# Moving the weights' subtraction of the first attention step from VectorE to GpSimd

## The chip, the cores and the metric

The kernel runs on 1 core of one Trainium2 chip. The metric is the device time of one execution in microseconds (us).

## The reference, cut to what matters

A graph layer is run on a graph of N = 1354 nodes with 512 features each. Its attention runs in two steps; each step picks, for each row, the largest probabilities until their sum reaches 0.9, drops the others and uses the rest as weights:

```python
h = relu(layernorm(x)); R = rownorm(adj + eye)
Z = 0; Xf = Xa = h
for s in range(2):
    logits = (Xa @ W1) @ W2 @ (Xa @ W3).T
    keep = top-p mask of softmax(logits) with p = 0.9
    A = softmax(where(keep, logits, -inf))
    Xf = R @ Xf
    Xa = A @ Xa
    Z = Z + Xf @ U1[s] + Xa @ U2[s]
x = x + layernorm(h + Z) * gamma + beta
# then a second layer: x + 1e-8 * sum-normalised adj @ (adj-normalised product of relu(layernorm(x)))
```

## The kernel before, in words

The 1354 rows are cut into NT = 11 tiles of 128 rows (the last has 74). A tile of exponentials of the logits, `Et(i)`, has 128 x 1354 elements of float32 and stays in SBUF for the whole attention step. Matrix products are made in three passes over a high and a low part of each operand, so each tile that TensorE consumes has its high part written by ScalarE (`..._high_part`) and its low part by VectorE (`..._low_part`).

The code is one hand-written program for each engine, in the order in which the engine runs it; engines wait for one another with named semaphores. After a search for each row's threshold, the first attention step (s = 0) does for each tile i:

- `choose(0, i)` (L1225, VectorE): writes the elements of the tile that are to be dropped into a slot `xs(i)` (two slots, i % 2), makes one round of eight (`round_of_eight`, L1212: MAX8, scan, compare, MATCH_REPLACE8) that takes the eight largest dropped ones back, and sets a flag for each row that is still short (L1243, `flags_made`). From i = 2 on it first waits for `weights_made`, since the slot must be free (L1230).
- `join_flags(i)` (L607, GpSimd): waits for `flags_made` and joins the 128 flags to one with a PARTITION_ALL_REDUCE (L610, `flags_joined`).
- `weigh(0, i)` (L1249, VectorE): waits for `flags_joined`, loads the joined flag into a register (L1253), skips the further rounds if it is zero, takes the reciprocal of the row's sum (L1275) and subtracts: `Et(i) - xs(i)` into `Et(i)` (L1276, `weights_made`).
- `panel_of_weights(11 + i)` (L1599, TensorE): waits for `weights_made` and turns the tile into PSUM with 11 transposes (L1543). ScalarE and VectorE write the panel's high and low part (L794, L1074).
- `graph_product` (L1547, 33 matrix products, L1562): the weights times the features. ScalarE scales the product (L808, after `weights_made`), TensorE turns it (L1473), and `project` (L1477, 24 products, L1486) makes queries and keys for the next step.

VectorE's loop of the step stands at L1309: in turn i it runs `weigh(0, i+2)`, `qk_low_part(i-2)`, `choose(0, i+3)`, `t_low_part(22+i-1)` (the low part of the turned product, which `project(i-1)` waits for) and `panel_low_part(11+i+1)`. TensorE's loop stands at L1634: in turn i it runs `panel_of_weights(11+i+1)`, the turn of product i-1, graph product i and `project(i-1)`. After the last turn come the logits of the second step (L1531).

In the second step (s = 1) `weigh` ends with the reciprocal, which raises `taken` (L1279), and GpSimd subtracts in `weights(i)` (L612, L615) with a wait for `taken`. GpSimd's program is one list: eleven `join_flags` for s = 0 (L650), then for s = 1 `join_flags` and `weights` in turn (L652), mixed with other small work from L656 on.

Of the kernel before, what the change touches and what calls it, by code (L numbers as in the profile page):

```python
# [33 lines left out]
ALU = mybir.AluOpType  # L34
# [14 lines left out]
AHEAD = 2  # L49
# [7 lines left out]
def gnn_kernel(nc, x, adj, w1, w2, w3, u1_0, u1_1, u2_0, u2_1, gamma, beta, out):  # L57
    N, D = x.shape
    NT = -(-N // P)
# [28 lines left out]
    with ctx:  # L88
# [62 lines left out]
        def Et(i):  # L151
            return E[0:rows(i), i * N:(i + 1) * N]
# [64 lines left out]
        def xs(i, pad=False):  # L217
            o = (i % 2) * (N + 8)
            return X[0:rows(i), o:o + N + (8 if pad else 0)]
# [85 lines left out]
        weights_made = sem("weights_made")  # L305
# [27 lines left out]
        taken = sem("taken")  # L333
# [5 lines left out]
        def uses(i):  # L339
            return i // 2 + 1  # L340
# [247 lines left out]
        @block.gpsimd  # L588
        def _(pool):
            nc.gpsimd.memset(draft_ident, 0.0).then_inc(ident_zeroed, 1)  # L590
            pool.wait_ge(ident_zeroed, 1)
            nc.gpsimd.affine_select(out=draft_ident, in_=draft_ident, compare_op=ALU.not_equal, fill=1.0, base=0,
                                    pattern=[[-1, P]], channel_multiplier=1).then_inc(ident_made, 1)
            for i in range(NT):

                pool.wait_ge(h_high, i + 1)
                nc.gpsimd.tensor_tensor(nat(XA, 1, i), xh(i), nat(XA, 0, i).bitcast(F32),
                                        ALU.subtract).then_inc(h_low, 1)
            own = [0]

            def link(ins):

                own[0] += 1
                ins.then_inc(pool_own, 1)
                pool.wait_ge(pool_own, own[0])

            def join_flags(m):  # L607

                pool.wait_ge(flags_made, m + 1)
                nc.gpsimd.partition_all_reduce(flag[:, 1:2], flag[:, 0:1], P, RMAX).then_inc(flags_joined, 1)  # L610

            def weights(i):  # L612

                pool.wait_ge(taken, i + 1)
                nc.gpsimd.tensor_tensor(Et(i), Et(i), xs(i), ALU.subtract).then_inc(weights_made, 1)  # L615

            def x1_tile(i):

                R = rows(i)
                pool.wait_ge(y_normed, i + 1)  # L620
                if i == 0:
                    pool.wait_ge(gb_loaded, 32)
                pool.wait_ge(xin_loaded[i % 2], 16 * uses(i))
                y = stg(i % 2, i)
                link(nc.gpsimd.tensor_tensor(y, y, AR[0:R, 0:D], ALU.mult))
                link(nc.gpsimd.tensor_tensor(y, y, AR[0:R, D:2 * D], ALU.add))
                nc.gpsimd.tensor_tensor(stg(2 + i % 2, i), stg(2 + i % 2, i), y, ALU.add).then_inc(x1_made, 1)

            def w_low_part(i):
                o = (2 + i % 2) * D  # L630
                pool.wait_ge(w_high, i + 1)
                nc.gpsimd.tensor_tensor(nat(XA, 1, i), AR[0:rows(i), o:o + D], nat(XA, 0, i).bitcast(F32),
                                        ALU.subtract).then_inc(w_low, 1)

            def scales(t):


                pool.wait_ge(reciprocals_made, t)
                link(nc.gpsimd.tensor_tensor(temp_pair, scale_pair, scale_pair, ALU.mult))
                link(nc.gpsimd.tensor_tensor(temp_pair, temp_pair, variances, ALU.mult))  # L640
                link(nc.gpsimd.tensor_scalar(temp_pair, temp_pair, -0.5, 1.5, ALU.mult, ALU.add))
                link(nc.gpsimd.tensor_tensor(scale_pair, scale_pair, temp_pair, ALU.mult))
                i = t - 2
                if 0 <= i < NT:
                    R = rows(i)
                    link(nc.gpsimd.tensor_tensor(scale_pair[0:R, 1:2], scale_pair[0:R, 1:2], dinv[0:R, i:i + 1], ALU.mult))
                link(nc.gpsimd.tensor_tensor(shift_pair, means, scale_pair, ALU.mult))
                nc.gpsimd.tensor_scalar(shift_pair, shift_pair, -1.0, None, ALU.mult).then_inc(scales_made, 1)

            for m in range(NT):  # L650
                join_flags(m)
            for i in range(AHEAD + 2):  # L652
                join_flags(NT + i)
                if i <= AHEAD:
                    weights(i)
            for i in range(NT + 3):  # L656
                if 1 <= i - 1 <= NT + 1:
                    scales(i - 1)
                if i + 1 + AHEAD < NT:
                    weights(i + 1 + AHEAD)  # L660
                if 0 <= i - 2 < NT:
                    x1_tile(i - 2)
                if i + 2 + AHEAD < NT:
                    join_flags(NT + i + 2 + AHEAD)
                if 0 <= i - 3 < NT:
                    w_low_part(i - 3)
# [291 lines left out]
        def _(dve):  # L958
            own = [0]

            def link(ins):

                own[0] += 1
                ins.then_inc(dve_own, 1)
                dve.wait_ge(dve_own, own[0])
# [283 lines left out]
            def weigh(s, i):  # L1249

                R = rows(i)
                dve.wait_ge(flags_joined, NT * s + i + 1)
                short = dve.value_load(flag[0:1, 1:2].bitcast(I32), min_val=0, max_val=2 ** 30)  # L1253
                with dve.If(short > 0):
                    with dve.Fori(0, MORE_ROUNDS):
                        round_of_eight(i, drained)

                    nc.vector.memset(turn[:, :], 0.0)
                    dve.drain()
                    nc.vector.tensor_tensor(turn[0:R, 0:1], cum[0:R, 0:1], T[0:R, i:i + 1], ALU.is_lt)  # L1260
                    dve.drain()
                    nc.vector.transpose(turned_flags[:, :], turn[:, :])
                    dve.drain()
                    nc.vector.tensor_reduce(small[:, 1:2], turned_flags[:, :], AX.X, ALU.max)
                    dve.drain()
                    counts = [dve.value_load(small[q:q + 1, 1:2].bitcast(I32), min_val=0, max_val=2 ** 30)
                              for q in range(0, P, 32)]
                    for q in range(4):
                        with dve.If(counts[q] > 0):
                            with dve.Fori(0, ALL_ROUNDS):  # L1270
                                round_of_eight(i, drained)
                            dve.drain()
                        dve.drain()
                if s == 0:
                    link(nc.vector.reciprocal(rD[0:R, i:i + 1], rD[0:R, i:i + 1]))  # L1275
                    nc.vector.tensor_tensor(Et(i), Et(i), xs(i), ALU.subtract).then_inc(weights_made, 1)  # L1276
                else:

                    nc.vector.reciprocal(rD[0:R, i:i + 1], rD[0:R, i:i + 1]).then_inc(taken, 1)  # L1279


            row_scale(0)
# [81 lines left out]
            def statistics(t):  # L1364

                i = t - 2
                if 0 <= i < NT:
                    R = rows(i)
                    dve.wait_ge(x1_made, i + 1)
                    link(nc.vector.bn_stats(x1_bn[0:R, :], stg(2 + i % 2, i)))  # L1370
                i = t - 1
                if 0 <= i < NT:
                    R = rows(i)
                    dve.wait_ge(product_made, 2 * NT + i + 1)
                    dve.wait_ge(part_loaded[i % 2], 16 * (total(i % 2) + uses(i)))
                    dve.wait_ge(taken, i + 1)
                    nc.vector.scalar_tensor_tensor(out=stg(i % 2, i), in0=ACC[i % 2][0:R, :], scalar=rD[0:R, i:i + 1],  # L1377
                                                   in1=stg(i % 2, i), op0=ALU.mult, op1=ALU.add).then_inc(product_read, 1)
                    dve.wait_ge(product_read, 2 * NT + i + 1)
                    link(nc.vector.bn_stats(y_bn[0:R, :], stg(i % 2, i)))  # L1380
                    nc.vector.bn_aggr(y_mean_var[0:R, :], y_bn[0:R, :])
                i = t - 2
                if 0 <= i < NT:
                    R = rows(i)
                    nc.vector.bn_aggr(x1_mean_var[0:R, :], x1_bn[0:R, :])
                if t >= 2:

                    dve.wait_ge(scales_made, t - 1)
                dve.drain()
                nc.vector.tensor_copy(means, mean_vars[:, :, 0])  # L1390
                nc.vector.tensor_scalar(variances, mean_vars[:, :, 1], LN_EPS, None, ALU.add).then_inc(var_made, 1)
# [377 lines left out]
```

## Time and profile before

| what | value |
|---|---|
| runs of the kernel before | 1076.24, 1076.52, 1077.02 us (median 1076.52) |
| span of the profiled execution, first to last instruction | 1071.2 us |
| busy: TensorE (PE), VectorE (DVE), ScalarE (ACT), GpSimd (POOL) | 853.1, 672.9, 306.8, 130.8 us |
| first attention step, from the first joined flag to the logits of the second step | 264.06 to 427.20 us |
| mean granted TensorE clock | 0.893 of full speed |

The profile is of one execution. It states the span of that execution and no time of its own beyond it; the median of the runs is 5.3 us longer than the span, which is what lies ahead of the first and behind the last instruction. PE is TensorE's matrix products and PEld its weight loads; a name ending in q is an engine's sequencer, such as POOLq. An "issue" behind an idle time means that nothing in the profile shows what the engine waited for. A clock of 1.00 is TensorE's level of 2.4 GHz, 0.50 that of 1.2 GHz.

### The profile page before, as it was taken

What the parts mean: (1) busy time and instruction counts of PE and PEld (TensorE: products, weight loads), DVE (VectorE), ACT (ScalarE), POOL (GpSimd) and SP (SyncE); (2) the same over time, 40 slices, a digit from 0 to 9 for tenths busy, and PEclk for the clock granted to TensorE, in tenths of its full rate; (3) what the DMA queues carried; (4) which work ended last, traced back from release to release, by engine and by line L of the source; (5) the groups of instructions that cost most, each with busy time, mean ns of one, the idle gap of its engine ahead of it and who ended that gap; (6) DMA issues with size and microseconds to landing.
All of it is one profiled execution on the core that took longest, in us unless ns stands there. A gap on an engine that the chain in (4) does not pass through costs nothing.

```text
span 1071.2 us, 10611 instructions
## 1 busy us (share of the span) xinstructions
PE 853.1 (80%) x3868; PEld 683.8 (64%) x3868; DVE 672.9 (63%) x1215; ACT 306.8 (29%) x441; POOL 130.8 (12%) x177
## 2 busy tenths in 40 slices
PE   3767999997799998689689874664444958999997
PEld 2656888775588886467477753553333737887885
DVE  6467988987988831757789978787662343442010
ACT  5554223121212222546677300001211323221000
POOL 2300000000000000000000022134444571000000
PEclk9978999999889997779889986887766888999999
DMA  8805554441111111836555531001111517433774
GB/s 286 274 4 199 200 219 175 187 193 60 47 45 40 40 60 46 285 93 187 159 217 219 197 124 45 1 21 30 31 38 35 178 41 212 137 102 140 260 250 152
DMA packets 63787, 140.09 MB, mean 131 GB/s; under 512 B 6496, under 2 KB 31300, under 8 KB 59492
## 3 DMA queue, kind: packets, MB, share of 16 engines
q1 hardware_dynamic: 63716, 139.26, 38.0%
q8 instruction: 31, 0.51, 0.2%
q14 instruction: 40, 0.33, 0.1%
HBM read 92.43 MB, written 46.80 MB: 130 GB/s over the span
## 4 chain that ended last, share of the span: by engine, by line
PE 40%; DVE 26%; issue 11%; ACT 8%; POOL 7%; DMA 7%; SPq 1%; DVEq 0%; POOLq 0%; ACTq 0%
PE ACC L1562 22%; PE BIG L1671 5%; DVE X L1141 5%; PE ACC L1486 3%; PE ACC L1580 3%; DVE cand L1215 3%; DVE X L1223 2%; ACT X L865 2%; DMA PAN<-panels_d 2%; PE BIG L1543 2%; DMA out_dram<-STG 2%; DVE state L1059 2%; PE BIG L1531 2%; DMA E<-in_adj_dram 2%; PE BIG L1504 2%
## 5 line engine op out<-in xcount | busy, mean ns | idle before, releaser
L1562 PE MATMUL ACC<-XA,PAN 128*128 128x512 f32 (+3 forms) x1452 | 352.3, 401 | 5.9 <-issue 5.7
L1562 PEld LDWEIGHTS ACC<-XA,PAN 128*128 128x128 f32 (+3 forms) x1452 | 274.7, 190 | 74.2 <-issue 7.2
L1562 PE MATMUL ACC<-XB,PAN 128*128 128x512 f32 (+3 forms) x726 | 189.7, 426 | 96.4 <-DVE STG L1377 77.3
L1562 PEld LDWEIGHTS ACC<-XB,PAN 128*128 128x128 f32 (+3 forms) x726 | 147.5, 205 | 136.2 <-issue 82.1
L1141 DVE SCALAR_TENSOR_TENSOR X<-E,state 128x1354 bf16<-128x1354 f32 (+1 forms) x104 | 163.8, 1624 | 0.2
L610 POOL PARTITION_ALL_REDUCE flag<-flag x22 | 8.0, 364 | 624.8 <-DVE flag L1243 562.1
L865 ACT ACTIVATE X<-E,state 128x1354 bf16<-128x1354 f32 (+1 forms) x56 | 79.1, 1414 | 14.7 <-DVE state L1195 14.7
L1074 DVE TENSOR_TENSOR PAN<-BIG,PAN 128x1408 fp32r<-128x1408 f32 x33 | 53.5, 1621 | 25.9 <-ACT PAN L794 25.5
L1671 PE MATMUL BIG<-PAN,TR 128*128 128x512 f32 (+1 forms) x264 | 64.9, 408 | 3.8 <-ACT E L755 3.3
L1671 PEld LDWEIGHTS BIG<-PAN,TR 128*128 128x128 f32 (+1 forms) x264 | 50.2, 191 | 18.6 <-issue 3.7
L808 ACT ACTIVATE STG<-ACC,state 128x512 f32<-128x512 f32 (+1 forms) x22 | 15.2, 689 | 158.5 <-issue 104.3
L1531 PE MATMUL BIG<-XB,Q 128*128 128x512 f32 (+1 forms) x132 | 43.2, 487 | 20.5 <-ACT E L755 17.6
L1448 DVE TENSOR_TENSOR STG<-ACC,STG 128x512 f32<-128x512 f32 (+1 forms) x11 | 7.6, 691 | 74.7 <-PE ACC L1562 74.7
L1554 PE MATMUL ACC<-XA,ident_r 128*128 128x512 f32 (+1 forms) x66 | 25.1, 463 | 36.8 <-DMA PAN<-panels_d 12.7
L1543 PE MATMUL BIG<-ident_r,E 128*128 128x128 f32 (+3 forms) x363 | 46.3, 279 | 9.4 <-DVE E L1276 5.8
L1215 DVE MAX8 cand<-X 128x8 f32<-128x1354 f32 (+1 forms) x33 | 51.9, 1571 | 1.1
L794 ACT CAST PAN<-BIG 128x1408 fp32r<-128x1408 f32 x33 | 43.8, 1329 | 27.9 <-PE BIG L1543 27.9
L1531 PEld LDWEIGHTS BIG<-XB,Q 128*128 128x128 f32 (+1 forms) x132 | 31.3, 253 | 32.0 <-issue 22.6
L1223 DVE MATCH_REPLACE8 X<-take,X 128x1362 f32<-128x1362 f32 (+1 forms) x33 | 51.5, 1561 | 0.0
L1543 PEld LDWEIGHTS BIG<-ident_r,E 128*128 128x128 f32 (+3 forms) x363 | 40.6, 144 | 14.6 <-DVE E L1276 6.9
L1059 DVE TENSOR_REDUCE state<-BIG 128x1 f32<-128x1354 f32 (+1 forms) x22 | 34.3, 1566 | 19.4 <-PE BIG L1531 19.2
L755 ACT ACTIVATE E<-BIG,state 128x1354 f32<-128x1354 f32 (+1 forms) x22 | 30.6, 1390 | 29.1 <-DVE state L1059 29.1
(174 smaller groups left out, 936.6 us busy)
## 6 DMA issues: line engine op xcount, KB each, us to landing
PAN<-panels_d SPq DMA_DIRECT2D x22, 1408.0 KB, 6.3
panels_d<-PAN SPq DMA_DIRECT2D x11, 1408.0 KB, 5.6
AR<-in_adj_dram SPq DMA_DIRECT2D x10, 677.0 KB, 6.6
E<-in_adj_dram SPq DMA_DIRECT2D x10, 677.0 KB
E<-in_adj_dram SPq DMA_DIRECT2D x10, 640.0 KB
ht_d<-XB SPq DMA_DIRECT2D x22, 256.0 KB, 3.6
XB<-ht_d SPq DMA_DIRECT2D x11, 512.0 KB, 4.5
xat_d<-TR SPq DMA_DIRECT2D x11, 512.0 KB, 3.0
```

The source lines that it names most:

```text
L794: nc.scalar.copy(pan(p % 2, 0), BIG[p % 2][:, 0:NW]).then_inc(panel_high, 1)
L865: last = nc.scalar.activation(X[0:R, N + 8:2 * N + 8].bitcast(BF16)[:, o:o + N], Et(i), f, bias=minus_try[0:R, i:i + 1], accum_out=out_[0: ...
L1059: nc.vector.tensor_reduce(nmax[0:R, i:i + 1], BIG[i % 2][0:R, 0:N], AX.X, ALU.max, negate=True).then_inc(max_made, 1)
L1074: nc.vector.tensor_tensor(pan(p % 2, 1), BIG[p % 2][:, 0:NW], pan(p % 2, 0).bitcast(F32), ALU.subtract).then_inc(panel_low, 1)
L1141: nc.vector.scalar_tensor_tensor(out=scratch(len(evaluated))[0:R, :], in0=Et(i), scalar=t_try[0:R, i:i + 1], in1=Et(i), op0=ALU.is_gt, op1 ...
L1215: sync(nc.vector.max(cand[0:R, :], xs(i)))
L1223: sync(nc.vector.match_replace(xs(i, pad=True), take[0:R, :], xs(i, pad=True), 0.0))
L1486: last = nc.tensor.matmul(ACC[1][:, which * P:which * P + c], wqk(which, wh, k), tr(n % 2, th, k)[:, 0:c], start=(m == 0), stop=(m == 3 * ...
L1531: last = nc.tensor.matmul(BIG[i % 2][0:R, a:b], Q[:, i * P:i * P + R], keys(half, a, b), start=(half == 0), stop=(half == 1))
L1543: last = nc.tensor.transpose(BIG[p % 2][0:c, k * P:k * P + R], src[:, k * P:k * P + c], ident[0:R, 0:R])
L1562: last = nc.tensor.matmul(acc[0:R, :], pan(slot, ph)[0:c, k * P:k * P + R], nat(rhs, rh, k), start=(m == 0), stop=(m == n - 1))
L1671: last = nc.tensor.matmul(BIG[i % 2][0:R, j * D:(j + 1) * D], tr(i % 2, th, k)[:, 0:R], u2(j, uh, k), start=(m == 0), stop=(m == 3 * KB - 1))
```

## The change

In the first attention step VectorE's `weigh` ends with the reciprocal, raising `taken`, as in the second step. GpSimd makes the subtraction in `weights(p)`, where p counts through both steps, directly behind `join_flags` of the same tile. The semaphore counts of the second step are shifted by 11.

```diff
-            def weights(i):
-
-                pool.wait_ge(taken, i + 1)
+            def weights(p):
+
+                i = p % NT
+                pool.wait_ge(taken, p + 1)
                 nc.gpsimd.tensor_tensor(Et(i), Et(i), xs(i), ALU.subtract).then_inc(weights_made, 1)
...
             for m in range(NT):
                 join_flags(m)
+                weights(m)
             for i in range(AHEAD + 2):
                 join_flags(NT + i)
                 if i <= AHEAD:
-                    weights(i)
+                    weights(NT + i)
             for i in range(NT + 3):
                 if 1 <= i - 1 <= NT + 1:
                     scales(i - 1)
                 if i + 1 + AHEAD < NT:
-                    weights(i + 1 + AHEAD)
+                    weights(NT + i + 1 + AHEAD)
...
-                if s == 0:
-                    link(nc.vector.reciprocal(rD[0:R, i:i + 1], rD[0:R, i:i + 1]))
-                    nc.vector.tensor_tensor(Et(i), Et(i), xs(i), ALU.subtract).then_inc(weights_made, 1)
-                else:
-
-                    nc.vector.reciprocal(rD[0:R, i:i + 1], rD[0:R, i:i + 1]).then_inc(taken, 1)
+                nc.vector.reciprocal(rD[0:R, i:i + 1], rD[0:R, i:i + 1]).then_inc(taken, 1)
...
-                    dve.wait_ge(taken, i + 1)
+                    dve.wait_ge(taken, NT + i + 1)
```

On GpSimd, from the end of the layer norm's work (L597) on, the order before is this; an `ISA` row without operands is the instruction that the trace calls MODIFY_POOL_CONFIG, the one with `flag<-flag` is the PARTITION_ALL_REDUCE:

```order
L597 TENSOR_TENSOR XA<-E,XA 74x512 [waits h_high]
L610 ISA
L610 ISA flag<-flag 128x1 [waits flags_made] x12
L615 ISA
L615 TENSOR_TENSOR E<-E,X 128x1354 [waits taken]
L610 ISA
L610 ISA flag<-flag 128x1 [waits flags_made]
```

Twelve joins follow one another there (eleven of the first step and the first of the second) behind a single MODIFY_POOL_CONFIG. The same place in the changed kernel, where the subtraction is line 616:

```order
L597 TENSOR_TENSOR XA<-E,XA 74x512 [waits h_high]
L610 ISA
L610 ISA flag<-flag 128x1 [waits flags_made]
L616 ISA
L616 TENSOR_TENSOR E<-E,X 128x1354 [waits taken]
L610 ISA
L610 ISA flag<-flag 128x1 [waits flags_made]
```

Each of the eleven joins of the first step now has a subtraction behind it, with a MODIFY_POOL_CONFIG ahead of either one.

On VectorE, at the end of `weigh(0, 0)` and the start of `choose(0, 1)`, before:

```order
L1275 RECIPROCAL state<-state 128x1
L1276 TENSOR_TENSOR E<-E,X 128x1354 [waits dve_own]
L1236 SCALAR_TENSOR_TENSOR X,small<-E,state 128x1354 [waits row_summed]
L1239 TENSOR_TENSOR cum<-state,small 128x1 [waits dve_own]
L1240 TENSOR_TENSOR state<-state,small 128x1
```

and in the changed kernel, whose lines there are shifted by one or two:

```order
L1276 RECIPROCAL state<-state 128x1
L1238 SCALAR_TENSOR_TENSOR X,small<-E,state 128x1354 [waits row_summed]
L1241 TENSOR_TENSOR cum<-state,small 128x1 [waits dve_own]
L1242 TENSOR_TENSOR state<-state,small 128x1
L1217 MAX cand<-X 128x8 [waits dve_own]
```

The subtraction is gone from VectorE's list and `choose` follows the reciprocal directly.

## Rows read from the trace of the kernel before

**Rows 1.** Page, part 1: busy time of each engine (share of the span) xinstructions.

```profile
PE 853.1 (80%) x3868; PEld 683.8 (64%) x3868; DVE 672.9 (63%) x1215; ACT 306.8 (29%) x441; POOL 130.8 (12%) x177
```

**Rows 2.** Busy time, granted clock and DMA by stretches, first step's loop.

```profile
core 0: us, PE busy (x) PEld busy (x) DVE busy (x) ACT busy (x) POOL busy (x), PEclk, DMA share, GB/s
...
332.00:344.00 12.00, 12.00 (x75) 10.47 (x74) 10.11 (x19) 2.94 (x5) 0.35 (x1) 1.00 0.12 45
...
356.00:368.00 12.00, 12.00 (x75) 10.46 (x73) 10.10 (x19) 2.94 (x5) 0.35 (x1) 1.00 0.12 46
```

**Rows 3.** Timeline of PE, the step's tail: start, duration, engine, line, operation [idle before].

```profile
392.00 0.89 PE L1543 MATMUL BIG<-ident_r,E 74*128 74x74 f32 x11
...
393.74 7.75 PE L1562 MATMUL ACC<-XA,PAN 128*128 128x512 f32 x33
...
405.69 9.49 PE L1562 MATMUL ACC<-XA,PAN 128*74 128x512 f32 x33
...
427.20 4.88 PE L1531 MATMUL BIG<-XB,Q 128*128 128x512 f32 x12 [0.96 <-DVE XB L1053]
```

**Rows 4.** Line L1276: duration in ns minimum/median/maximum, first and last start.

```profile
L1276 DVE TENSOR_TENSOR E<-E,X x11: 1565/1570/1571, 267.7 to 377.5; 128x1354 f32<-128x1354 f32 x10, 74x1354 f32<-74x1354 f32 x1
```

**Rows 5.** Timeline of POOL in the first step: the first join.

```profile
264.06 0.38 POOL L610 PARTITION_ALL_REDUCE flag<-flag  x1 [220.64 <-DVE flag L1243]
```

**Rows 6.** Timeline of POOL in the second step, where joins and subtractions alternate.

```profile
609.37 0.35 POOL L610 PARTITION_ALL_REDUCE flag<-flag  x1 [233.64 <-DVE flag L1243]
617.21 3.06 POOL L615 TENSOR_TENSOR E<-E,X 128x1354 f32<-128x1354 f32 x1 [7.49 <-issue]
626.30 0.38 POOL L610 PARTITION_ALL_REDUCE flag<-flag  x1 [6.03 <-issue]
634.44 3.12 POOL L615 TENSOR_TENSOR E<-E,X 128x1354 f32<-128x1354 f32 x1 [7.76 <-issue]
...
684.80 3.03 POOL L615 TENSOR_TENSOR E<-E,X 128x1354 f32<-128x1354 f32 x1 [7.62 <-issue]
```

**Rows 7.** Line L610 on POOL: ns minimum/median/max, first and last start, idle before.

```profile
L610 POOLq MODIFY_POOL_CONFIG  x22: 1/7/11, 43.4 to 804.5; - x22
L610 POOL PARTITION_ALL_REDUCE flag<-flag x22: 350/364/380, 264.1 to 811.1; - x22
...
  issue: 62.7, 10
```

**Rows 8.** Line L615 on POOL, the same columns.

```profile
L615 POOL TENSOR_TENSOR E<-E,X x11: 3027/3049/3120, 617.2 to 822.0; 128x1354 f32<-128x1354 f32 x10, 74x1354 f32<-74x1354 f32 x1
L615 POOLq MODIFY_POOL_CONFIG  x10: 83/83/83, 609.7 to 677.2; - x10
...
  issue: 37.3, 5
```

**Rows 9.** Timeline of POOL late in the second step: changes between join and other work.

```profile
794.26 1.26 POOL L632 TENSOR_TENSOR XA<-AR,XA 128x512 fp32r<-128x512 f32 x1 [6.67 <-issue]
...
811.12 0.38 POOL L610 PARTITION_ALL_REDUCE flag<-flag  x1 [6.82 <-issue]
```

**Rows 10.** Timeline of DVE in the second step, around a subtraction on POOL.

```profile
618.47 1.84 DVE L1216 TENSOR_TENSOR_SCAN cum<-cand,cum 128x8 f32<-128x8 f32 x1
...
627.82 0.16 DVE L1279 RECIPROCAL state<-state 128x1 f32<-128x1 f32 x1 [3.92 <-issue]
```

**Rows 11.** The columns of rows 2, for stretches of the second step.

```profile
610.00:627.00 17.00, 12.03 (x46) 9.46 (x46) 12.65 (x24) 0.00 (x0) 3.43 (x2) 0.82 0.36 133
...
677.00:685.00 8.00, 8.00 (x37) 6.58 (x36) 6.44 (x14) 0.00 (x0) 0.38 (x2) 0.88 0.00 1
...
820.00:840.00 20.00, 9.39 (x30) 7.57 (x31) 6.71 (x12) 6.95 (x9) 15.59 (x24) 0.66 0.30 92
```

**Rows 12.** Chain of waits at the start of the first step's loop: start, us, what.

```profile
291.27 4.74 issue
296.02 9.67 PE ACC L1562 x33
```

## The prediction

> **What bounds the kernel now.** I began with busy time by engine. TensorE leads at 80%, VectorE has 63%, GpSimd 12% [rows 1], which makes GpSimd look free for anything. Such shares are averages, so I went on to the stretch that the change touches. In the loop of the first attention step the table of stretches shows PE busy for 12.00 of every 12.00 us at a granted clock of 1.00, and DVE for 10.1 [rows 2]. One turn of the loop, one tile, is 12.0 us of PE, and the subtraction lies in DVE's slack. It takes 1.57 us and is made eleven times, the last at 377.5 us [rows 4], while PE turns that last tile only at 392.00 [rows 3]. Nothing waits for it there. Only at the loop's start does DVE hold PE: the chain has 4.74 us of waiting ahead of the second graph product at 296.02, which then runs for 9.67 us [rows 12].
>
> Then I looked at what GpSimd does when it alternates between joining flags and subtracting, as the second step does already. A join takes 0.36 us and a subtraction 3.05 us [rows 7, 8], yet subtractions start at 617.21 and, four later, at 684.80 [rows 6]: one per 16.90 us. Between a join and the next subtraction lies idle time put down to "issue": 7.49, 7.76 and 7.62 us in the rows shown [rows 6], 37.3 us in all five cases [rows 8], 7.46 each. From a subtraction to the next join it is 6.03 [rows 6]; over all ten changes of that kind 62.7 us [rows 7], 6.27 each. A MODIFY_POOL_CONFIG of under 0.1 us stands in each gap; I read the gap as the time in which GpSimd changes to the other routine, and call it a swap. The cycle is 0.38 + 7.46 + 3.06 + 6.00 = 16.90.
>
> In the first step there is no swap now: the joins stand together behind one MODIFY_POOL_CONFIG at 43.4 us [rows 7], and the first join starts at 264.06 after 220 us of waiting [rows 5].
>
> **The change part by part.** *Removed:* eleven subtractions of 1.57 us from DVE [rows 4], 17.3 us. In the loop they are worth nothing, because PE has no idle time there. At the start two of them stand in DVE's list between the first panel's low part and the second panel's, which the graph product at 296.02 waits for: 2 x 1.57 = 3.1 us, the only gain on offer.
>
> *Added:* eleven subtractions of 3.05 us on GpSimd, 11 extra MODIFY_POOL_CONFIGs ahead of them and 11 more ahead of the joins behind them (the last before the first join of the second step, where GpSimd waits for hundreds of microseconds [rows 6], so it is covered). No DMA is issued by the kernel for this, and SP's list does not change.
>
> *The new wait and what is queued behind it.* GpSimd's list is now join 0, subtraction 0, join 1, subtraction 1. `weigh` of a tile on DVE waits for its join; the join cannot start before the subtraction of the tile before is done and the routine is swapped back; the subtraction waits for its own swap. `choose` waits besides for the subtraction of two tiles before, which frees its slot; that one is done a cycle earlier and costs nothing. So the cycle of the second step becomes the cycle of the first. Does anything else lengthen it? From a join's end at 626.68 [rows 6] DVE needs 1.1 us to the reciprocal at 627.82 [rows 10], then one `choose`. In the second step `choose` has two rounds of eight and DVE still waited 3.92 us at that reciprocal [rows 10]; here it has one round. A small DVE operation beside a subtraction on GpSimd can be held: a scan of 8 elements a row took 1.84 us and ended at 620.31 [rows 10], just behind the subtraction's end at 620.27 [rows 6]. Here that can delay a flag or the scan by at most one subtraction, 3 us, and the flag is due only when the swap back is over, 6 us after the subtraction. PE needs 12.0 us per tile, under 16.9. Its `project` waits for a product's low part, which stands behind `choose` on DVE; that wait moves PE's work later inside a cycle, but what GpSimd waits for (the reciprocal and the flag of DVE) does not hang on that tile's PE work. GpSimd's cycle is therefore the bound: 16.90 us per tile instead of 12.0.
>
> *The sum.* Join 0 ends at 264.06 + 0.38 = 264.44 [rows 5], as before, since nothing ahead of it changes. Subtraction 0 starts one swap later, 264.44 + 7.46 = 271.90. Subtraction 10 starts ten cycles later, at 440.90, and ends 3.04 us on, at 443.94. From PE's turn of the last tile to the logits of the second step the kernel now takes 427.20 - 392.00 = 35.20 us [rows 3], whose second graph product takes 9.49 us already. I add 1.9 us, since PE comes out of a wait at the tail's beginning: the graph product after the wait at the start took 9.67 us [rows 12], the first one of the tail 7.75 [rows 3]. The logits then start at 443.94 + 35.20 + 1.90 = 481.0 instead of 427.20, **53.8 us later**. The 3.1 us at the start are lost in this, for every tile now waits for GpSimd. Everything behind the logits is unchanged and moves along: span 1071.2 + 53.8 = 1125.0, and with the 5.3 us by which the median exceeds the span, 1076.5 + 53.8 = **1130.3 us**.
>
> *The bounds.* A swap is the one price that is not shown in this place. Towards the subtraction or other work the rows show 6.67 [rows 9] to 7.76 [rows 6], back to a join 6.00 (the rest of the cycle above) to 6.82 [rows 9]. With 3.44 of work the cycle lies between 16.1 and 18.0, ten cycles between 8 us under and 11 us over my sum: 1122 to 1141. I take 16.90 because it is measured over four whole cycles of the same two instructions. The tail may miss its 1.9 us or have as much again.
>
> *A rule beside the rows.* The gap does not start when the call is made: the idle time of 220.64 us before the join at 264.06 ended with its flag and not with an "issue" [rows 5], its MODIFY_POOL_CONFIG being at 43.4 [rows 7]. A swap runs while GpSimd waits. In the second step 1.1 us of waiting for the reciprocal lie inside the 7.46, and they do here too, so the sum is the same whether they hide a part of the swap or come on top of it.
>
> The Trainium skill, GPSIMD Engine Reference, section 2.1 Instruction dispatch, says that the first call of a routine that was just loaded pays some 6 us (5.95 measured) with no instruction of its own in the profile, and that ModifyPoolConfig brings the code. The trace agrees on a hidden gap; it is longer towards the subtraction, 7.46, and it is spent ahead of the call when there is a wait. By that figure both ways, an estimate, the cycle would be 15.3 us and the time 1113.
>
> **The rivals.**
> *No swap to pay, so faster.* The place is GpSimd between a join and its subtraction. For it: in the first step no join shows a swap [rows 5], and the gaps of the second step might come from its transfers (133 GB/s in one cycle [rows 11], 45 in the first step's loop [rows 2]). If both swaps together fell under 12.0 - 3.4 = 8.6 us a tile, GpSimd would keep up, PE would be the bound again and the 3.1 us at the start would be gained: 1073.4. Against it: the swap that ended at 684.80 took 7.62 us [rows 6] in a stretch with 1 GB/s [rows 11].
> *Shorter swaps, still the bound.* With the quieter DMA the way to the subtraction might be as short as the way back, 6.00: the cycle is then 15.4, ten of them 14.6 us less, and 1.5 comes off the first swap: 1114. Against it, none in my rows is under 6.67 [rows 9].
> *PE becomes the bound through its clock.* It will wait in every turn, and in the second step the granted clock over a stretch with waits fell to 0.66 [rows 11]. At 0.66 a turn is 12.0 / 0.66 = 18.2 us, 1.3 above GpSimd's cycle, 13 us in ten turns: 1143. It decides from a mean of 0.71 (12.0 / 16.9) downwards. Against it: in a stretch where PE was busy for 12.03 of 17.00 us, much as it will be here, the clock was 0.82 [rows 11].
> *The change does not do what it says:* the order of both engines shows the subtraction moved and the MODIFY_POOL_CONFIGs with it, so I leave no chance for that.
>
> **How the numbers follow.** GpSimd's cycle bounds at about 16.9 us: 0.84. Shorter swaps: 0.06. PE's clock: 0.06. No swap to pay: 0.04. The forecast is the first case, 1130. Its own bounds give 1122 to 1141 and the tail 2 us on either side; the range takes in the shorter swaps at 1114 with up to 1.9 off the tail, and the clock at 1143: 1112 to 1143. About 0.2%, 2 us, is what a measurement of this kernel can tell from no change. Only the last case gains by more than that (0.03, and 0.01 for swaps just long enough to eat that gain); all others are slower, 0.96.
>
> **What would show it.** Right, step by step: POOL's subtractions of the first step start about 16.9 us apart with 7 to 8 us and 6 us of unexplained idle time before and behind each; the first starts near 271.9, the last ends near 444; PE is idle in every turn of the loop; DVE waits for joins at the reciprocal; the logits of the second step start near 481, and from there on the two traces agree. Wrong: subtractions 12 us apart with PE full (no swap), 15 us apart (shorter swaps), or POOL waiting for `taken` or for flags with PE never idle (PE or DVE as the bound).

## The result, and the profile after

The changed kernel takes 1129.63 us (median of 4 runs, 1127.91 to 1132.23), the kernel before 1076.38 us beside it (1073.72 to 1077.02). The ratio is 1.0514, with a 95% interval of 1.0493 to 1.0535: slower by 53 us, where the forecast was 1130.0 in a range of 1112 to 1143.

The busy time by engine, first part of the page of the changed kernel, shows almost nothing of it:

```profile
PE 865.5 (77%) x3868; PEld 694.2 (62%) x3868; DVE 682.8 (61%) x1204; ACT 307.3 (27%) x441; POOL 164.9 (15%) x188
```

Against [rows 1], POOL has eleven instructions and 34.1 us more, DVE eleven instructions less, and POOL is still busy for 15% only. The loss lies between its instructions. The timeline of POOL in the changed kernel, first step (start, us, engine, line, operation, count, idle time before and what ended it):

```profile
266.45 0.38 POOL L610 PARTITION_ALL_REDUCE flag<-flag  x1 [222.95 <-DVE flag L1245]
273.88 3.02 POOL L616 TENSOR_TENSOR E<-E,X 128x1354 f32<-128x1354 f32 x1 [7.05 <-issue]
282.96 0.38 POOL L610 PARTITION_ALL_REDUCE flag<-flag  x1 [6.05 <-issue]
290.63 3.03 POOL L616 TENSOR_TENSOR E<-E,X 128x1354 f32<-128x1354 f32 x1 [7.30 <-issue]
...
433.66 0.38 POOL L610 PARTITION_ALL_REDUCE flag<-flag  x1 [6.11 <-issue]
441.18 3.09 POOL L616 TENSOR_TENSOR E<-E,X 74x1354 f32<-74x1354 f32 x1 [7.14 <-issue]
```

It is the picture of [rows 6], now in the first step. From the first to the last subtraction there are ten cycles of (441.18 - 273.88) / 10 = 16.73 us, in place of PE's 12.0. The waits of the same stretch, 264 to 481 us, in the changed kernel (engine, line and what it waited for: us in all, times, longest):

```profile
POOL E L616 <- issue: 79.5, 11, 7.5
...
POOL flag L610 <- issue: 60.3, 10, 6.3
DVE state L1276 <- issue: 57.6, 11, 9.0
...
PE ACC L1470 <- DVE XB L1055: 21.3, 9, 3.6
```

The reader is to see two kinds of gap on POOL, 79.5 / 11 = 7.23 us towards a subtraction and 60.3 / 10 = 6.03 us towards a join. With 3.07 (the mean of the eleven subtractions) and 0.38 of work they make the cycle, 16.71. DVE waits ahead of L1276, the reciprocal, in every tile. The profile puts that down to "issue", but from the second tile on the reciprocal starts some 1.2 us behind the end of a join (418.25 behind 417.08, 435.21 behind 434.04): DVE waits for the joined flag.

The end of the step on PE (timeline of the changed kernel, the same columns):

```profile
431.37 1.39 PE L1540 MATMUL BIG<-ident_r,E 128*128 128x128 f32 x11
436.06 0.66 PE L1470 MATMUL ACC<-ident_r,STG 128*128 128x128 f32 x4 [3.31 <-DVE XB L1055]
436.48 9.40 PE L1559 MATMUL ACC<-XA,PAN 128*128 128x512 f32 x33
445.72 2.79 PE L1483 MATMUL ACC<-TR,PAN 128*128 128x128 f32 x24
448.35 0.89 PE L1540 MATMUL BIG<-ident_r,E 74*128 74x74 f32 x11
...
450.08 7.77 PE L1559 MATMUL ACC<-XA,PAN 128*128 128x512 f32 x33
...
462.06 7.95 PE L1559 MATMUL ACC<-XA,PAN 128*74 128x512 f32 x33
...
482.02 4.88 PE L1528 MATMUL BIG<-XB,Q 128*128 128x512 f32 x12 [0.96 <-DVE XB L1055]
```

Line 1540 is the turn of a tile, 1559 the graph product, 1483 `project`, 1528 the logits of the second step. These start at 482.02 instead of 427.20 [rows 3], 54.8 us later; the span grew from 1071.2 to 1126.1, by 54.9. So all of the loss lies between the first join and these logits, or ahead of the first join: that step alone went from 163.14 us (264.06 to 427.20) to 215.57 (266.45 to 482.02), by 52.4, and the 2.4 left came ahead of it. There a graph product at 234.95 took 9.29 us where it had taken 7.67, at a granted clock of 0.91 from 231 to 250 us where it had been 1.00. The change has no part in this: two of the kernels below that have it start their first join at 263.43 and 263.98. The experiments are compared by the same stretch, first join to logits, called the step's length below.

And PE's clock, in the stretches of the changed kernel (columns of [rows 2]):

```profile
266.00:283.00 17.00, 6.51 (x24) 4.87 (x25) 12.01 (x19) 2.03 (x3) 3.45 (x3) 0.60 0.08 31
...
317.00:333.00 16.00, 9.60 (x45) 8.49 (x43) 10.90 (x16) 0.69 (x1) 3.16 (x2) 0.72 0.09 34
333.00:350.00 17.00, 15.69 (x85) 13.50 (x84) 10.96 (x18) 4.65 (x8) 3.75 (x3) 0.86 0.08 32
...
366.00:383.00 17.00, 13.26 (x81) 11.07 (x79) 11.09 (x18) 4.14 (x8) 3.47 (x2) 1.00 0.09 32
...
417.00:434.00 17.00, 13.66 (x72) 11.64 (x72) 11.20 (x19) 3.07 (x6) 3.52 (x3) 0.90 0.08 31
```

PE is idle in a part of each of these stretches. Its clock is low at first, 0.60 and 0.72, and 0.90 to 1.00 later; over the ten cycles from 273.88 to 441.18 it is 0.83. It is lowest in the cycle from 324.24 to 340.72, at 0.59, and GpSimd's cycle there is 16.48 us, as long as the others. So PE isn't the bound, at the low clock either.

### The profile page after: what moved, and what is told of

Its sections match the earlier page's. It is cut to its first block, busy times and chain, and to the rows that moved or that the text cites. A ratio compares the mean times of both kernels' runs of the same rounds, so it can differ in the third digit from the quotient of the medians.

```text
span 1126.1 us, 10655 instructions
## 1 busy us (share of the span) xinstructions
PE 865.5 (77%) x3868; PEld 694.2 (62%) x3868; DVE 682.8 (61%) x1204; ACT 307.3 (27%) x441; POOL 164.9 (15%) x188
## 4 chain that ended last, share of the span: by engine, by line
PE 31%; DVE 24%; issue 21%; POOL 9%; ACT 7%; DMA 6%; SPq 1%; DVEq 1%; POOLq 0%; ACTq 0%
PE ACC L1559 16%; DVE X L1143 5%; PE BIG L1668 5%; POOL E L616 4%; PE ACC L1577 2%; DMA PAN<-panels_d 2%; ACT X L867 2%; DVE cand L1217 2%; DVE X L1225 2%; DVE state L1061 2%; PE BIG L1528 2%; DMA E<-in_adj_dram 2%; PE BIG L1501 2%; ACT E L757 1%; DVE PAN L1076 1%
## 5 line engine op out<-in xcount | busy, mean ns | idle before, releaser
L1559 PE MATMUL ACC<-XA,PAN 128*128 128x512 f32 (+3 forms) x1452 | 359.9, 408 | 0.0
L1559 PEld LDWEIGHTS ACC<-XA,PAN 128*128 128x128 f32 (+3 forms) x1452 | 281.2, 194 | 69.7
L1559 PE MATMUL ACC<-XB,PAN 128*128 128x512 f32 (+3 forms) x726 | 186.1, 420 | 102.8 <-DVE STG L1374 81.1
L1559 PEld LDWEIGHTS ACC<-XB,PAN 128*128 128x128 f32 (+3 forms) x726 | 144.8, 201 | 141.8 <-issue 82.9
L610 POOL PARTITION_ALL_REDUCE flag<-flag x22 | 8.3, 377 | 564.6 <-DVE flag L1245 442.9
L616 POOL TENSOR_TENSOR E<-E,X 128x1354 f32<-128x1354 f32 (+1 forms) x22 | 67.4, 3065 | 118.6 <-issue 118.6
L1540 PE MATMUL BIG<-ident_r,E 128*128 128x128 f32 (+3 forms) x363 | 48.7, 288 | 26.6 <-POOL E L616 23.2
L1276 DVE RECIPROCAL state<-state 128x1 f32<-128x1 f32 (+1 forms) x22 | 3.6, 163 | 94.5 <-issue 94.5
L1528 PE MATMUL BIG<-XB,Q 128*128 128x512 f32 (+1 forms) x132 | 44.1, 495 | 19.9 <-ACT E L757 16.9
```

The source lines that it names most:

```text
L1528: last = nc.tensor.matmul(BIG[i % 2][0:R, a:b], Q[:, i * P:i * P + R], keys(half, a, b), start=(half == 0), stop=(half == 1))
L1540: last = nc.tensor.transpose(BIG[p % 2][0:c, k * P:k * P + R], src[:, k * P:k * P + c], ident[0:R, 0:R])
L1559: last = nc.tensor.matmul(acc[0:R, :], pan(slot, ph)[0:c, k * P:k * P + R], nat(rhs, rh, k), start=(m == 0), stop=(m == n - 1))
```

## The experiments

Each was run beside the kernel before on its chip; its median there was 1074.65 us for the three with the joins on VectorE, 1073.01 for the control with the plain join alone and for the reverse of the change, and 1072.58 for the other four. Ratios are to that.

**No swap: the changed kernel with a plain join.** In the first step the join becomes an ordinary two-input operation of GpSimd, so that GpSimd never changes its routine there.

```diff
-                nc.gpsimd.partition_all_reduce(flag[:, 1:2], flag[:, 0:1], P, RMAX).then_inc(flags_joined, 1)
+                if m < NT:
+                    nc.gpsimd.tensor_tensor(flag[:, 1:2], flag[:, 0:1], flag[:, 0:1], ALU.mult).then_inc(flags_joined, 1)
+                else:
+                    nc.gpsimd.partition_all_reduce(flag[:, 1:2], flag[:, 0:1], P, RMAX).then_inc(flags_joined, 1)
```

> The changed kernel, but in the first step the join is a plain multiplication of the flag column with itself on GpSimd (it leaves the join across the rows out: only row 0 of a tile is looked at), so GpSimd stays with one routine; the eleven subtractions stay on GpSimd. Theory (the two swaps per tile are the cost): subtractions 12 us apart, PE without idle time in the loop, 1071 to 1076 us. Rival (the slower subtraction on GpSimd, its handing over through taken, or its sharing of SBUF access with VectorE is the cost): subtractions 14 us or more apart and over 1095 us.

Measured: 1075.65 us, ratio 1.0020 (1.0001 to 1.0038), step's length 164.56 us. The timeline of POOL in this kernel:

```profile
269.47 4.34 POOL L619 TENSOR_TENSOR E<-E,X 128x1354 f32<-128x1354 f32 x1 [3.57 <-DVE state L1279]
...
323.15 3.08 POOL L619 TENSOR_TENSOR E<-E,X 128x1354 f32<-128x1354 f32 x1 [2.01 <-DVE state L1279]
332.90 0.19 POOL L611 TENSOR_TENSOR flag<-flag 128x1 f32<-128x1 f32 x1 [6.67 <-DVE flag L1248]
335.10 3.08 POOL L619 TENSOR_TENSOR E<-E,X 128x1354 f32<-128x1354 f32 x1 [2.01 <-DVE state L1279]
```

In the first step no gap ends with an "issue" any more; GpSimd waits for flags and reciprocals, and the subtractions of the loop are 11.95 us apart. The 5% are gone with the swaps. But the move has gained nothing either, and the timeline of DVE in this kernel shows why:

```profile
269.31 1.61 DVE L1241 SCALAR_TENSOR_TENSOR X<-E,state 128x1354 f32<-128x1354 f32 x1
...
270.96 2.87 DVE L1244 TENSOR_TENSOR cum<-state,small 128x1 f32<-128x1 f32 x1
```

Line 1244 works on one element a row, and takes 156 ns at its shortest. Here it starts at 270.96 and ends at 273.83, just behind the subtraction that began on GpSimd at 269.47 and ends at 273.81. That subtraction lasted 4.34 us instead of 3.08: what lies behind the end of DVE's SCALAR_TENSOR_TENSOR at 270.92 is 2.89 us, about a subtraction alone. Each of the two engines thus stood still while the other read. The Trainium skill, SBUF — State Buffer, section "SBUF: two separate sides", says that GpSimd and a VectorE operation with two inputs in SBUF share a pair of ports as an exclusive lock, and that whichever starts first holds it for its whole instruction; both rows agree. DVE is held like this in the first four tiles, where PE still waits for each tile, by some 2.7 us each (four rows of line 1244 with a mean of 2.90).

**The control: the plain join alone.** The kernel before with the same edit, so that what the easier join is worth is known.

> The kernel before with the plain multiplication in place of the first step's join (row 0 of a tile only; the join across the rows is left out), the subtraction on VectorE: the control of the run without swaps. Theory (with no swap, the move gained nothing at the loop's start since VectorE's small operations are held by the subtraction on GpSimd): 1070 to 1074 us, 1 to 4 us below the run without swaps. Rival (the plain join itself costs what that run missed): as slow as it, 1075 us or more.

Measured: 1071.72 us, ratio 0.9999 (0.9971 to 1.0028); logits at 427.12, where the last kernel has them at 430.27. Without swaps the move costs about 3 us in the traces; the intervals of the two ratios overlap, so the times alone can't tell this from nothing. It is no gain of 3.1. PE turns the first tile at 271.26 here and at 273.87 there, behind a subtraction of 4.34 us instead of 1.57, and the second at 280.44 and 284.21, after DVE was held as well.

**The swap alone.** The kernel before, VectorE still subtracting, with a GpSimd operation of two elements a row behind each join of the first step.

```diff
             for m in range(NT):
                 join_flags(m)
+                link(nc.gpsimd.tensor_tensor(pairs[:, 0:2], pairs[:, 0:2], pairs[:, 0:2], ALU.mult))
```

> The kernel before, with the subtraction on VectorE, and behind each join of the first step a multiplication of 2 elements a row on GpSimd that nothing waits for, so that GpSimd swaps twice a tile. Theory: the joins of the first step come 0.4 + 7.2 + 0.2 + 6.0 = 13.8 us apart instead of 12.0, the eleventh at about 403 instead of 375, the tail's first turn at 406 to 410 instead of 392, the time 1088 to 1094 us. Rival (swaps alone are harmless, they only hurt ahead of a subtraction that is waited for): 1074 to 1078 us with joins 12 us apart.

Measured: 1094.24 us, ratio 1.0204 (1.0172 to 1.0237), step's length 184.91 us, 21.8 more than before. The timeline of POOL in this kernel:

```profile
263.29 0.38 POOL L610 PARTITION_ALL_REDUCE flag<-flag  x1 [220.53 <-DVE flag L1244]
271.40 0.18 POOL L652 TENSOR_TENSOR pairs<-pairs 128x2 f32<-128x2 f32 x1 [7.74 <-issue]
277.47 0.38 POOL L610 PARTITION_ALL_REDUCE flag<-flag  x1 [5.89 <-issue]
...
399.66 0.38 POOL L610 PARTITION_ALL_REDUCE flag<-flag  x1 [6.11 <-issue]
```

An operation of 0.18 us costs 2%: (399.66 - 263.29) / 10 = 13.64 us a tile instead of 12.0. The cycle and the time, 0.2 us above its range, are about as expected; the last tile is not, being turned at 414.28 instead of 406 to 410. The eleven gaps towards the small operation are 7.20 us on average, though it waits for nothing: in the changed kernel, then, the 1.2 us from a join to its reciprocal are hidden in the swap and don't come on top of it. The changed kernel's cycle is this one and a subtraction, 13.64 + 3.07 = 16.71 against 16.73. In that sum the swaps cost 1.6 us a tile above PE's 12.0 and the subtraction 3.1, but only because the swaps had filled the cycle already: without them, in the first experiment, the same subtraction fits under PE's 12 us.

**More work on GpSimd.** The changed kernel with a multiplication of 640 elements a row, read by nobody, behind each subtraction of the first step.

```diff
                 join_flags(m)
                 weights(m)
+                nc.gpsimd.tensor_tensor(AR[:, 2048:2688], AR[:, 2048:2688], AR[:, 2048:2688], ALU.mult)
```

> The changed kernel with 128x640 more elements multiplied in place on GpSimd behind each subtraction of the first step, about 1.6 us each by the 1.27 us of 128x512, no swap more. Theory (GpSimd's cycle is the bound without slack): the subtractions are 16.7 + 1.6 = 18.3 us apart and the time rises by ten times 1.6 to 1143 to 1148 us. Rival (another chain has slack to GpSimd, such as PE at a low clock or VectorE's round through the flags): less than half of it, under 1138 us.

Measured: 1135.86 us, ratio 1.0592 (1.0557 to 1.0627). POOL's timeline in this kernel:

```profile
271.26 3.02 POOL L616 TENSOR_TENSOR E<-E,X 128x1354 f32<-128x1354 f32 x1 [6.90 <-issue]
274.26 1.24 POOL L654 TENSOR_TENSOR AR<-AR 128x640 f32<-128x640 f32 x1
281.21 0.38 POOL L610 PARTITION_ALL_REDUCE flag<-flag  x1 [5.71 <-issue]
...
449.47 3.10 POOL L616 TENSOR_TENSOR E<-E,X 74x1354 f32<-74x1354 f32 x1 [7.20 <-issue]
```

The time is below what was expected: I had priced the operation at 1.6 us and it took 1.24, and the kernel before was some 4 us faster on this chip. It lies in the range that I had given to the rival, under 1138; what decides against the rival is the trace. The cycle is (449.47 - 271.26) / 10 = 17.82 us, 1.09 longer, and the step's length 226.38 us, 10.8 longer: of ten times 1.24, 87% came through. GpSimd's cycle has next to no slack, as it must if it is the bound. The rest is scatter of the swaps: 17.82 - 1.24 is 16.58, and the next kernel has 16.45.

**VectorE's order.** The changed kernel with `qk_low_part(i-2)`, which PE waits for, ahead of `weigh`, which waits for the join.

```diff
-                if i + 2 < NT:
-                    weigh(0, i + 2)
                 if i >= 2:
                     qk_low_part(i - 2)
+                if i + 2 < NT:
+                    weigh(0, i + 2)
```

> The changed kernel, with VectorE's low part of queries and keys ahead of weigh in each turn, so that TensorE's turn of a product no longer waits behind the wait for the join. Theory (GpSimd's cycle is the bound and that wait of TensorE's lies beside it): the subtractions stay 16.7 us apart, and only the tail moves: its first transposes start with the end of subtraction 10 instead of 4.1 us later, 1124 to 1130 us. Rival (TensorE's 3.3 us of waiting per tile are part of the cycle): 25 us and more are gained, under 1108 us.

Measured: 1123.22 us, ratio 1.0475 (1.0438 to 1.0513); subtractions 16.45 us apart, the last ending at 438.36. PE's timeline in this kernel:

```profile
422.42 4.93 PE L1483 MATMUL ACC<-TR,PAN 128*128 128x128 f32 x24 [3.96 <-DVE TR L1047]
...
440.22 0.89 PE L1540 MATMUL BIG<-ident_r,E 74*128 74x74 f32 x11
...
454.24 9.20 PE L1559 MATMUL ACC<-XA,PAN 128*74 128x512 f32 x33
```

PE now turns the last tile 1.9 us behind the last subtraction, in the changed kernel 448.35 - 444.27 = 4.1. So the wait for `qk_low_part` cost 2.2 us once, at the step's end, and nothing in the loop. The other 1.9 us are still there, and in this order PE waits for `t_low_part` instead, 3.96 us ahead of `project` at 422.42. The time is 0.8 us under its range. The step is 3.25 us shorter than the changed kernel's: 2.2 from this and 2.8 from ten cycles that are 0.28 shorter, less 1.9 for a tail of 35.5 us with a graph product of 9.20 in it. That the cycle is shorter I can't put down to the edit, being within the scatter of the swaps above.

**The joins on VectorE.** If alternating is the cost, GpSimd may be left with the subtraction alone. VectorE transposes the flags by itself, takes the maximum of each block of 32 rows, and loads four registers in place of one.

```diff
-                nc.vector.tensor_tensor(flag[0:R, 0:1], cum[0:R, 0:1], T[0:R, i:i + 1],
-                                        ALU.is_lt).then_inc(flags_made, 1)
+                link(nc.vector.tensor_tensor(turn[0:R, 0:1], cum[0:R, 0:1], T[0:R, i:i + 1], ALU.is_lt))
+                link(nc.vector.transpose(turned_flags[:, :], turn[:, :]))
+                link(nc.vector.tensor_reduce(small[:, 1:2].bitcast(I32), turned_flags[:, :], AX.X, ALU.max))
...
-                pool.wait_ge(flags_made, m + 1)
-                nc.gpsimd.partition_all_reduce(flag[:, 1:2], flag[:, 0:1], P, RMAX).then_inc(flags_joined, 1)
+                return
...
-                dve.wait_ge(flags_joined, NT * s + i + 1)
-                short = dve.value_load(flag[0:1, 1:2].bitcast(I32), min_val=0, max_val=2 ** 30)
+                firsts = [dve.value_load(small[q:q + 1, 1:2].bitcast(I32), min_val=0, max_val=1)
+                          for q in range(0, P, 32)]
+                short = firsts[0] + firsts[1] + firsts[2] + firsts[3]
```

On the changed kernel, where GpSimd subtracts in both steps:

> The changed kernel, with the flags of both steps joined on VectorE (transpose, maximum, four register loads) instead of by GpSimd's PARTITION_ALL_REDUCE; all subtractions on GpSimd. Theory (the swaps are the cost): no swap in either step, the first step at 12 us a tile as before the change and the second step's cycle of 17 to 24 us shorter by 3 to 6 us a tile; 1015 to 1050 us, and 0 to 4 us above the kernel with the first step's subtraction on VectorE and the same joins. Rival (the time follows where the subtraction runs): still above 1080 us.

Measured: 1102.22 us, ratio 1.0253 (1.0221 to 1.0286). On the kernel before, where GpSimd subtracts in the second step alone:

> The kernel before, with the flags of both steps joined on VectorE: no swap in either step; the first step's subtraction on VectorE, the second step's on GpSimd. Theory: the first step stays as it is, since PE bounds it, the second step loses its swaps: 1015 to 1048 us. Rival (the second step is bound by PE, ScalarE or VectorE and the swaps lie beside it): 1068 to 1080 us.

Measured: 1095.46 us, ratio 1.0197 (1.0162 to 1.0233). And with the second step's subtraction on VectorE as well (that edit is shown with the last experiment):

> As the kernel before with the flags joined on VectorE, and the second step's subtraction on VectorE too (1.57 us a tile), so that no small operation of VectorE is held by a subtraction on GpSimd (2.7 us a tile in the run without swaps). Theory (sharing costs more than the subtraction saves): 5 to 15 us below the version with the second step's subtraction on GpSimd. Rival (taking 1.57 us a tile off VectorE is worth more than the sharing costs): 5 to 15 us above it.

Measured: 1082.46 us, ratio 1.0058 (1.0033 to 1.0082), within what was expected against the one before it; the first two missed by far, the second of them outside the rival's range too. The swaps were gone, but I had counted the four register loads at a fraction of what they take. The chain of waits of the second of these kernels, in one tile (start, us, what):

```profile
304.08 0.20 DVEq L1252
...
305.00 0.52 DVEq L1252
...
306.17 0.18 DVEq L1252
...
306.66 0.46 issue
307.12 0.17 DVE state L1276
```

From 304.08 to 307.12 VectorE's sequencer loads and adds: 3.0 us here, 3.0 to 3.7 in the tiles beside it. With the 10.1 us of work of [rows 2] that is more than PE's 12.0. The logits start at 444.48 in this kernel instead of 427.20, so 17 of its 21 us are lost in the first step. That the loads make all of the 17 is argued, not shown. Between the first two, one of these changes only: subtracting on GpSimd in the first step costs 1102.22 / 1095.46, 0.6% here too. Between the last two: with the joins off GpSimd, taking the second step's subtractions off it as well gains 13 us. No swap is saved there, as there is none; a subtraction of 1.57 us takes the place of one of up to 4.43 that shares the port. Which of the two, the longer subtraction or what it holds up, gives how much of the 13 was not told apart.

**The reverse of the change.** The kernel before with the second step's subtraction on VectorE too, joins left on GpSimd.

```diff
-                if s == 0:
-                    link(nc.vector.reciprocal(rD[0:R, i:i + 1], rD[0:R, i:i + 1]))
-                    nc.vector.tensor_tensor(Et(i), Et(i), xs(i), ALU.subtract).then_inc(weights_made, 1)
-                else:
-
-                    nc.vector.reciprocal(rD[0:R, i:i + 1], rD[0:R, i:i + 1]).then_inc(taken, 1)
+                link(nc.vector.reciprocal(rD[0:R, i:i + 1], rD[0:R, i:i + 1]))
+                nc.vector.tensor_tensor(Et(i), Et(i), xs(i), ALU.subtract).then_inc(weights_made, 1)
...
-                    dve.wait_ge(taken, i + 1)
+                    dve.wait_ge(weights_made, NT + i + 1)
...
-                pool.wait_ge(taken, i + 1)
-                nc.gpsimd.tensor_tensor(Et(i), Et(i), xs(i), ALU.subtract).then_inc(weights_made, 1)
+                return
```

> The reverse of the change: the kernel before with the second step's subtraction on VectorE too, the joins left on GpSimd in both steps. Theory (swaps and the subtraction's 3 us on GpSimd bound the second step, as they came to bound the first): the first cycles of the second step lose their swaps and come to some 13.5 us instead of 16.9, the later ones lose the 3.05 us of the subtraction on GpSimd; 1040 to 1055 us. Rival (VectorE bounds the second step and pays 1.57 us a tile more): 1076 us and above.

Measured: 1047.95 us (1042.15 to 1048.17), ratio 0.9748 (0.9709 to 0.9787): faster than both kernels. POOL's timeline in the second step of this kernel:

```profile
610.94 0.35 POOL L610 PARTITION_ALL_REDUCE flag<-flag  x1 [233.18 <-DVE flag L1242]
624.25 0.35 POOL L610 PARTITION_ALL_REDUCE flag<-flag  x1 [12.96 <-DVE flag L1242]
637.59 0.35 POOL L610 PARTITION_ALL_REDUCE flag<-flag  x1 [12.99 <-DVE flag L1242]
...
700.85 0.38 POOL L610 PARTITION_ALL_REDUCE flag<-flag  x1 [6.29 <-issue]
...
721.66 0.38 POOL L610 PARTITION_ALL_REDUCE flag<-flag  x1 [6.51 <-issue]
```

The first joins are 13.3 us apart instead of the 16.9 of [rows 6] and GpSimd waits for flags, not for itself. From 700.85 on, 20.8 to 22.1 apart, the gaps with an "issue" are back, since the layer norm's small operations, which also stand in GpSimd's list, still alternate with the joins. The logits of the second step start at 427.21, as in the kernel before, so the whole gain of 25 us lies behind them. How much of it is swaps saved, and how much is the subtraction taken off GpSimd (worth 13 us above, where there was no swap to save), was not told apart.

## Why the prediction was right, and where it was not

**The bound, right.** GpSimd's cycle with two swaps took PE's place: 16.73 us against the 16.90 taken from [rows 6]. Shown by taking the swaps away (the loss goes), by adding them alone (2% of the 5) and by lengthening the cycle (87% comes through).

**The sizes.** Against the sum, in us: the first join +2.4 (ahead of the change), the first swap 7.05 for 7.46, -0.4; ten cycles -1.7; PE's tail begun late +4.1; the tail itself 33.67 for 37.10, -3.4. Together +1.0, 482.02 for 481.0. That it came out so close is in part luck: without their signs these misses add up to 12 us.

**Missed: where the tail begins.** The sum let PE turn the last tile when its subtraction ends, 444.27; it came at 448.35. I had said that PE's wait moves its work later inside a cycle, named `t_low_part` as what it waits for, and then left this out of the sum. What PE waits for ahead of the turn of a product (L1470), in nine tiles, is `qk_low_part` (L1055), which stands behind `weigh`'s wait for the join in DVE's list. So PE is still in the product before, 436.48 to 445.88, and its `project` when the last tile is ready. The run with VectorE's other order takes 2.2 of these 4.1 us away; the other 1.9 stay when PE waits for `t_low_part` in its place.

**Missed: the tail's 1.9 us.** The two graph products after the last turn took 7.77 and 7.95 us: there was no slow one. I had added 1.9 to a tail that had one already [rows 3].

**The rivals.** Shorter swaps: the way to the subtraction was 7.23, not 6.00, with 32 GB/s of DMA as with 133 [rows 11]; so quiet queues don't shorten it. PE's clock: it was to decide from a mean of 0.71 downwards. Over the ten cycles the mean was 0.83, near the 0.82 that I had taken from [rows 11], and 12.0 / 0.83 = 14.5 us is under GpSimd's 16.73. For a while it was lower: PE was busy for 4.63 of 11 us from 317 to 328, and from 328 to 337 ran at 0.50, the level of 1.2 GHz; GpSimd's cycle stayed as it was. The figure of the Trainium skill, GPSIMD Engine Reference, section 2.1 Instruction dispatch, about 6 us for a routine just loaded, agrees with the way back to the join, 6.03, and is short for the way to the subtraction; the 15.3 us cycle that I worked out from it was not seen. No swap: rightly unlikely, but its price was wrong. I gave it 1073.4, a gain of 3.1 for two subtractions off DVE at the start; the kernel without swaps was no faster than before, because the subtraction is longer there and each engine held the other at their common port. I had seen that holding in [rows 10] and counted it as harmless in the cycle, which it was: the compare that makes the flag took 2.50 us at 341.35, beside a subtraction, and was due only later. In the rival, where DVE is needed at once, I forgot it.

**What lies around the span.** I added 5.3 us to the span, read from the median of before. The profiled execution of the changed kernel took 1127.91 us with a span of 1126.1, so 1.8, and every other execution with a span on record has 1.7 to 1.9. So the 5.3 us are not what lies ahead of the first and behind the last instruction: some 3.5 of them were the difference between the profiled execution and the median. The forecast, 1076.5 + 53.8, does not hang on it.

## What to carry to other kernels

An engine that is busy for 12% is not free: look at the gaps between two kinds of work where it already alternates, and price a move by the whole cycle, both gaps included. Keep one kind of routine on GpSimd within a loop, or let the other engine with slack do the odd operation: here the move that pays is the reverse one, with 2.5%. And a large two-input operation moved from VectorE to GpSimd isn't off VectorE's time if VectorE then works on two inputs beside it.

## What the hardware showed that I had not expected

- An operation of VectorE on 128x1 elements took 2.87 us instead of 0.16 beside a subtraction on GpSimd, and a subtraction 4.34 instead of 3.08 behind a large one on VectorE; a MAX8 that lay wholly beside a subtraction (671.77, in the second step of the changed kernel) kept its 1.57.
- A swap is paid in both directions and not at the same price: 7.23 us on average towards an ordinary operation, 6.03 towards the join, eleven and ten times in one step. Whether the 7.23 belong to the change or to what a join leaves behind it is open: no trace has two joins with much less than 9 us between them.
- Loading four flags into registers and adding them cost VectorE 3.0 us in the tile shown, up to 3.7 in others.
